# Two graph attention layers in one kernel: layer 1's first chunk takes its columns in two parts, and layer 0's last chunk is finished inside it

## The chip, the cores and the metric

The kernel runs on one core of one Trainium2 chip. The metric is the device time of one execution in microseconds (us), the median over several runs. The runs shown of the kernel before took 661.27, 662.31 and 663.01 us.

## The reference

```
Layer 0 (4096 items, 4096 entities, 64 features, adj 4096x4096, slope 0.2):
  score[i,j] = leaky_relu( (x W0 a0_src)[i] + (E W0 a0_dst)[j] )
  att = softmax_j( adj[i,j] > 0 ? score : -9e15 )
  x1  = layernorm( x + elu( att @ E + x ) )
Layer 1 (the same adj, slope 0.01):
  wh = x1 W1;  score[i,j] = leaky_relu( (wh a1_src)[i] + (wh a1_dst)[j] )
  att = softmax_j( adj[i,j] > 0 ? score : -1e9 )
  out = layernorm( x1 + att @ wh + bias )
```

Rows i of layer 0 are independent of each other. Each row of layer 1 needs x1 of all 4096 columns j: as the matrix that is summed, through its score t[j], and, as this kernel computes the softmax, through the row's largest t[j] over its edges.

## The kernel before, in words

The 4096 rows are 32 tiles of 128. Each layer goes through them in five chunks of 4, 8, 8, 8 and 4 tiles (`WIDTHS`), so there are ten chunks C = 0 to 9, and chunk 5 (`NC`) is layer 1's first. The adjacency is read once, turned into fp8 (`v`) during layer 0 and kept in SBUF.

Inside a chunk a loop runs over the 32 column tiles J, called steps here. A step with R tiles is made of: R TensorE matmuls of the tile of `v` with a diagonal matrix `D` of per-row numbers, into one of three PSUM buffers (L986); a term max(S, tau), which either VectorE adds afterwards (L816) or ScalarE writes before the matmuls (L605, a "seeded" step; `SEEDS` says how many a chunk has, as far as the buffer order allows); ScalarE's exponential into `Pm` (L613); two steps later TensorE's products into `acc` (L941 and, in layer 0, L948). Each engine has its own instruction list in program order, so what an engine waits for holds back all that stands behind it.

Beside its own steps a chunk does this work for others:

- VectorE takes the row maxima of the next chunk (`row_max`, L722): a product of `v` and `u_row` (the scores t of all columns, spread over the partitions) with a maximum, 2048 columns at a time, two for each tile. `diagonals` (L728 to L745) then makes the next chunk's `D` and `flag` from them, at step 30.
- The epilogue of the chunk before (`epilogue`, L379 to L437) runs on GpSimd: it adds the flag term (L398, L401), divides (L405), adds x (L408), in layer 0 applies elu (L411 to L417), normalizes (L425 to L430) and makes the products of the scores (L434, L435). VectorE gives the reciprocal (L441), the two sums (L753, L757) and the sums of the scores (L763, L765) at fixed steps (`AFTER_WIDE`, `AFTER_LAST`, `IN_LAYER_1`); ScalarE saves the accumulators (L543, L548), the projected rows (L560, L565, L567) and the exponential of elu (L573).
- The new scores go through TensorE (`turn_rows`), ScalarE (`save_rows`) and SyncE's queue to DRAM and back into `u_row` and `S_row`.

Between chunk 4 and chunk 5 (`LASTS`, `FIRSTS`) this flow is broken off. The maxima of chunk 5 are taken in four pieces for each tile (`early`): columns 0 to 1152, to 2304, to 3584 and the last 512. The first two pieces stand in chunk 4 from step 10 (`EARLY_J`), the third behind chunk 4's last step. Then the whole epilogue of chunk 4 runs on VectorE, the extremes of all t and s are taken over all partitions through TensorE (`ext_out`, `ext_max`, `ext_in`), the scalars and columns made from them (`t_scalars`, `s_scalars`), the last u is spread (`u_diagonals`, `spread_u`, `save_u`), the last four pieces are taken, and `diagonals(5)` releases chunk 5. Chunk 5 then takes all sixteen maxima of chunk 6, and `column_totals` at its step 1.

```python
users += [("sums", C - 1)] * (J == PROJECT)
if layer(C) == 0: users += [("rows", C - 1)] * (J == at("rows", C))
users += [("step", JT * C + J)]
```

This list hands out the three PSUM buffers in turn. A step is seeded only where the user three places before it is a step of the same chunk.

## Time and profile before

| | |
|---|---|
| median of 3 runs | 662.31 us |
| profiled execution: its time, its span | 661.77 us, 660.0 us |
| VectorE busy | 575.0 us (87%) |
| ScalarE busy | 516.2 us (78%) |
| TensorE matmuls busy | 515.8 us (78%) |
| GpSimd busy | 191.6 us (29%) |
| mean granted TensorE clock | 0.954 of 2.4 GHz |
| stretch of chunk 4, first step to last exponential | 320.5 to 366.5 us |
| from there to chunk 5's first matmul | 366.5 to 390.6 us |
| chunk 5, first matmul to chunk 6's diagonals written | 390.6 to 436.2 us |

In the rows, PE is TensorE, PEld its weight loads, DVE VectorE, ACT ScalarE, POOL GpSimd, SP SyncE (SPq its queue). A row of the timeline has its start, its duration, the engine, the line, the operation, output<-inputs, the count of merged instructions, and in brackets the idle time before it and who ended it. Durations of neighbours on one engine overlap a little, so the distance of two starts is the cost of an instruction in a row of equal ones.

### The profile page before, as it was taken

The page shows a single profiled execution, that of the slowest core. Times are in us where ns is not written, and L with a number is a line of the kernel's source. Part 1 is how long each engine was busy: PE and PEld are TensorE (multiplying, and loading weights), DVE is VectorE, ACT ScalarE, POOL GpSimd, SP SyncE. Part 2 cuts the span into 40 slices and gives each one's busy share as a digit, 9 for nine tenths or more (in the row PEclk, how much of TensorE's full clock was granted, in tenths as well). Part 3 has the DMA queues.
Part 4 walks back from the last instruction along what each step waited for, and adds up shares of the span by engine and source line. Part 5 has one row for each costly group of instructions (what it writes and reads, how often), then busy time and mean ns, then how long its engine had stood idle before and what let it go on. Part 6 is the DMA issues. An engine that isn't in the chain of part 4 may idle for free.

```text
span 660.0 us, 14220 instructions
## 1 busy us (share of the span) xinstructions
PE 515.8 (78%) x6038; PEld 230.8 (35%) x6039; DVE 575.0 (87%) x729; ACT 516.2 (78%) x592; POOL 191.6 (29%) x143
## 2 busy tenths in 40 slices
PE   1304779899989799999988318778897898899894
PEld 1202345343443344444454203233333233333341
DVE  3888998999999898888467889989998998899685
ACT  0855998899999996898676227979997899699673
POOL 0110000388028850672083000004311450232240
PEclk9999889899999899999998758999999999999998
DMA  7899885687478727430200000000000001000000
GB/s 165 319 360 334 280 285 210 241 288 257 180 242 291 250 94 287 132 126 2 73 3 18 1 32 1 1 33 1 2 9 33 1 1 33 1 1 18 1 17 9
DMA packets 18631, 76.46 MB, mean 116 GB/s; under 512 B 6552, under 2 KB 8776, under 8 KB 10376
## 3 DMA queue, kind: packets, MB, share of 16 engines
q1 hardware_dynamic: 17560, 74.63, 32.5%
q8 instruction: 47, 0.77, 0.5%
q0 software_dynamic: 256, 0.80, 0.4%
q10 hardware_dynamic: 752, 0.13, 0.1%
q14 instruction: 16, 0.13, 0.1%
HBM read 74.47 MB, written 1.09 MB: 114 GB/s over the span
## 4 chain that ended last, share of the span: by engine, by line
PE 31%; DVE 25%; ACT 20%; issue 14%; DMA 4%; POOL 3%; SPq 1%; POOLq 0%; ACTq 0%; DVEq 0%
PE acc L941 16%; ACT Pm L613 14%; DVE junk L722 12%; PE zps L986 9%; DVE zps L816 8%; PE acc L948 4%; DMA adj_in<-in_adj 4%; ACT zps L605 2%; ACT v L506 2%; SPq L350 1%; DVE v L701 1%; DVE tAB L697 1%; ACT u_row L522 1%; DVE tot L757 0%; DVE tot L753 0%
## 5 line engine op out<-in xcount | busy, mean ns | idle before, releaser
L613 ACT ACTIVATE Pm<-zps,ebias 128x1024 f32<-128x1024 f32 (+1 forms) x320 | 293.4, 933 | 82.6 <-DVE zps L816 68.3
L722 DVE CUSTOM_DVE_ANT_0 junk<-v,u_row 128x2048 int8<-128x2048 int8 (+3 forms) x136 | 304.6, 2261 | 2.0 <-ACT v L506 1.8
L986 PE MATMUL zps<-D,v 128*128 128x128 bf16 x2048 | 173.7, 224 | 56.1 <-DVE D L744 29.1
L986 PEld LDWEIGHTS zps<-D,v 128*128 128x128 fp8e4 x2048 | 118.7, 99 | 216.3 <-issue 87.3
L816 DVE SCALAR_TENSOR_TENSOR zps<-S_row,tau_col,zps 128x1024 f32<-128x1024 f32 (+1 forms) x136 | 142.0, 1050 | 50.6 <-PE zps L986 47.7
L605 ACT ACTIVATE zps<-S_row,ntau_col 128x1024 f32<-128x1024 f32 (+1 forms) x184 | 176.6, 960 | 5.4
L941 PE MATMUL acc<-Pm,X 128*32 128x512 f32 (+1 forms) x1280 | 145.5, 527 | 20.2 <-ACT Pm L613 17.8
L941 PE MATMUL acc<-Pm,VE 128*32 128x512 f32 (+1 forms) x1280 | 148.6, 538 | 8.5 <-ACT Pm L613 3.9
L398 POOL TENSOR_TENSOR tAB<-flag,totW 128x520 f32<-128x520 f32 (+1 forms) x8 | 10.3, 1287 | 282.5 <-issue 138.7
L948 PE MATMUL acc<-Pm,ones 128*32 128x256 f32 (+1 forms) x1280 | 87.8, 347 | 0.0
L948 PEld LDWEIGHTS acc<-Pm,ones 128*32 128x32 f32 x1280 | 43.1, 115 | 72.2 <-issue 62.7
L701 DVE TENSOR_SCALAR v<-adj_in 128x2048 fp8e4<-128x2048 int32 x44 | 62.7, 1428 | 1.0 <-DMA adj_in<-in_adj 1.0
L506 ACT ACTIVATE v<-adj_in,tanh_bias 128x2048 fp8e4<-128x2048 int32 x20 | 39.7, 2003 | 7.9 <-DMA adj_in<-in_adj 7.9
L941 PEld LDWEIGHTS acc<-Pm,X 128*32 128x32 f32 x1280 | 25.4, 108 | 42.4 <-ACT Pm L613 29.7
L941 PEld LDWEIGHTS acc<-Pm,VE 128*32 128x32 f32 x1280 | 25.8, 110 | 28.1 <-ACT Pm L613 11.6
L466 POOL TENSOR_SCALAR var<-tot 128x8 f32<-128x8 f32 (+1 forms) x10 | 7.7, 773 | 64.6 <-DVE tot L757 64.6
L405 POOL TENSOR_TENSOR o<-o,rden 128x512 f32<-128x512 f32 (+1 forms) x8 | 13.2, 1644 | 27.4 <-DVE rden L441 27.4
L401 POOL TENSOR_TENSOR o<-o,tAB 128x520 f32<-128x520 f32 (+1 forms) x8 | 13.5, 1687 | 25.8 <-ACT o L560 14.7
L467 POOL TENSOR_TENSOR rstd<-var,mhalf 128x8 f32<-128x8 f32 (+1 forms) x10 | 18.1, 1809 | 0.8
L887 PE MATMUL acc<-identf,ext 128*2 128x128 f32 (+2 forms) x3 | 1.1, 374 | 21.3 <-DVE ext L659 21.3
L506 ACT ACT_TABLE_LOAD x1 | 1.3, 1283 | 19.1 <-DMA adj_in<-in_adj 19.1
L425 POOL TENSOR_SCALAR mean<-tot 128x8 f32<-128x8 f32 (+1 forms) x8 | 6.4, 804 | 30.3 <-DVE tot L753 30.3
(147 smaller groups left out, 286.4 us busy)
## 6 DMA issues: line engine op xcount, KB each, us to landing
adj_in<-in_adj SPq DMA_DIRECT2D x64, 1024.0 KB, 5.6
S_row<-S_rows_scratch SPq DMA_DIRECT2D x5, 512.0 KB, 3.7
S_row<-S_rows_scratch SPq DMA_DIRECT2D x3, 256.0 KB, 3.1
u_row<-u_row_scratch SPq DMA_DIRECT2D x3, 256.0 KB, 3.5
out<-tAB SPq DMA_DIRECT2D x3, 256.0 KB, 2.6
S_row<-S_rows_scratch POOLq DMA_DIRECT2D x1, 512.0 KB, 11.1
S_row<-S_rows_scratch POOLq DMA_DIRECT2D x1, 256.0 KB, 8.0
out<-tAB SPq DMA_DIRECT2D x2, 128.0 KB, 2.0
```

Source lines behind the costliest of these rows:

```text
L401: ns.tensor_tensor(o[:, 0:n, :], o[:, 0:n, :], tA[:, 0:n, :], ALU.add).then_inc(flag_added, 1)
L405: link(ns.tensor_tensor(h, h, per_row(rden[:, 0:n]), ALU.mult))
L467: g.tensor_tensor(rstd[:, 0:R(C)], var[:, 0:R(C)], mhalf[:, 0:R(C)], ALU.pow).then_inc(rstd_done, 1)
L506: a.activation(v[:, H // 2, H % 2 * HALF:(H % 2 + 1) * HALF], adj_in[:, H % AB, :], ACT.Tanh, bias=tanh_bias[:, :], scale=40.0, saturate=F ...
L605: a.activation(zps[:, buf("step", n), 0:R(C) * P], S_row[:, C % 2, 0:R(C) * P], ACT.Relu, bias=ntau_col[:, n % JT:n % JT + 1]).then_inc(se ...
L613: a.activation(Pm[:, k % PB, 0:R(C) * P], zps[:, buf("step", k), 0:R(C) * P], ACT.Exp, bias=ebias[:, int(seeded(k)), J:J + 1])\
L701: d.tensor_scalar(v[:, H // 2, H % 2 * HALF:(H % 2 + 1) * HALF], adj_in[:, H % AB, :], 0.0, 0.5, ALU.is_gt, ALU.subtract, saturate=False). ...
L722: d.tensor_tensor_reduce(out=junk[:, at % 2, 0:cols.stop - cols.start], in0=v_bytes[:, rt, cols], in1=u_row[:, cols], scale=1.0, scalar=-3 ...
L816: d.scalar_tensor_tensor(z, S_row[:, C % 2, 0:R(C) * P], tau_col[:, J:J + 1], z, ALU.max, ALU.add).then_inc(z_done, 1)
L941: last = t.matmul(acc[s * F + f:s * F + f + G, 0, 0:w], V[:, f:f + G], Pm[:, k % PB, s * w:(s + 1) * w], start=first, stop=end)
L948: last = t.matmul(acc[q * G:(q + 1) * G, 1, 0:w], ones[:, :], Pm[:, k % PB, q * w:(q + 1) * w], start=first, stop=end)
L986: last = t.matmul(zps[:, buf("step", k), r * P:(r + 1) * P], v[:, chunks[C][1] + r, J * P:(J + 1) * P], D[:, C % 2, r, :], start=(r * P % ...
```

## The change

- Chunk 4 takes, from step 4 and one at each step, the first 2048 columns of chunk 6's maxima (8 pieces, with one of each tile) among two pieces of 1280 columns for each tile of chunk 5; at steps 25 to 28 come four pieces of columns 2560 to 3584 of chunk 5. Chunk 3's scores reach `u_row` within chunk 4, through `u_diagonals(3)` on VectorE, `spread_u` on TensorE (two matmuls of 512 columns) and `save_spread_u` on ScalarE, at steps 21 to 23. `diagonals(5)` stands at step 30 of chunk 4, from columns 0 to 3584 (`KNOWN` = 28 tiles) alone.
- Chunk 5 starts right behind chunk 4 with that D. Chunk 4's epilogue runs on GpSimd in chunk 5, its VectorE parts at steps 7, 11, 14 and 17. VectorE takes chunk 6's columns 2048 to 3584 at steps 1 to 16, `column_totals` at step 21, the last 512 columns of chunk 5 at steps 22 and 23, a second set of maxima, `D` and weights (`second_diagonals`) at step 24, and the last 512 columns of chunk 6 at steps 24 to 28. Steps 28 to 31 use the second `D` and sum into the second bank of `acc`.
- The two parts are projected with four matmuls and added with weights exp(least g - g) in GpSimd's epilogue of chunk 5 (two operations more).
- Extremes in layer 1 come from a bound, the norms of the score vectors, made in chunk 0 (`norms` at step 8, three VectorE operations; two on GpSimd; `bounds` at step 14, eight VectorE operations). The per-column arrays have one copy for each layer.
- The number of seeded steps asked for goes from 12 to 24 in chunk 4 and from 28 to 26 in chunk 5. With the new order of buffers VectorE adds the term in steps 0, 1, 2, 3, 5, 17, 23, 24 of chunk 4 (20 steps before) and 0, 1, 2, 5, 20, 21, 24, 27 of chunk 5 (4 steps before).

```diff
-SEEDS = ((29, 28, 28, 16, 12), (28, 18, 18, 10, 0))
+SEEDS = ((29, 28, 28, 16, 24), (26, 18, 18, 10, 0))
-    EARLY_J = 10
+    EARLY_J = 4
+    IN_FIRST = dict(elu=9, sums=11, squares=14, scores=17, rows=19, maxima=22, second=24, totals=21)
+    KNOWN = JT - WIDTHS[0][-1]
+    PART = WIDTHS[1][0]
+    SPREAD = (NC - 2, NC - 1)
...
+            if C == NC:
+                first_spread = rows(SPREAD[0]).start
+                ends = [0, first_spread // 2, first_spread, KNOWN * P, N]
+            elif C == NC + 1:
+                ends = [0, QW, KNOWN * P, N]
+            else:
+                ends = [0, QW, N]
...
+            if C == NC - 1:
+                early = [(NC + 1, r, 0) for r in range(R(NC + 1))]
+                for q in range(2):
+                    for r in range(R(NC)):
+                        early.insert(3 * (q * R(NC) + r) // 2, (NC, r, q))
+                n = len(early)
+                late = [(NC, r, 2) for r in range(R(NC))]
+                return [piece for i, piece in enumerate(early) if EARLY_J + i * 17 // n == J] + \
+                       [piece for i, piece in enumerate(late) if at("rows", C) + 3 + i == J]
+            if C == NC:
+                n = R(nxt)
+                return [(nxt, r, 1) for r in range(n) if 1 + r * 18 // n == J] + \
+                       [(NC, r, 3) for r in range(R(NC)) if at("maxima", C) + r // 2 == J] + \
+                       [(nxt, r, 2) for r in range(n) if at("second", C) + r * 5 // n == J]
...
+            if C == NC:
+                eng.wait_ge(weights_done, 1)
+                link(ns.tensor_tensor(o[:, 0:2 * n, :], o[:, 0:2 * n, :],
+                                      part_weight[:, :].unsqueeze(2).broadcast_to([P, 2 * n, F1]), ALU.mult))
+                link(ns.tensor_tensor(o[:, 0:n, :], o[:, 0:n, :], o[:, n:2 * n, :], ALU.add))
...
+            def save_spread_u(C):
+                act.wait_ge(uspread_done, JT // GT + C - SPREAD[0] + 1)
+                act.wait_ge(max_done, 2 * JT)
+                a.activation(u_row[:, rows(C)], zps[:, buf("u", C), 0:R(C) * P], ACT.Copy).then_inc(u_saved, 1)
...
+            def norms():
+                link(d.tensor_tensor(wsq, wbc[:, 2:4, :], wbc[:, 2:4, :], ALU.mult))
+                link(d.tensor_reduce(norm2[:, :], wsq, AX.X, ALU.add))
+                d.tensor_scalar(norm2[:, :], norm2[:, :], 1.01 * F, 1.0, ALU.mult, ALU.add).then_inc(norm2_done, 1)
+            def bounds():
+                dve.wait_ge(bound_done, 1)
+                g = bound[:, 1:2], bound[:, 1:2], bound[:, 0:1]
+                link(d.tensor_scalar(uoff[:, 1:2], bound[:, 1:2], 1.0, None, ALU.add))
+                t_scalars(1, g)
+                s_scalars(1, g)
...
+            def second_diagonals():
+                row_terms(NC, slice(len(segments(NC)) - 1, len(segments(NC))))
+                write_diagonals(NC, PART)
+                link(d.tensor_copy(g_parts[:, 1, :], g8[:, 0:PART]))
+                link(d.tensor_tensor(um_known[:, :], um_known[:, :], um8[:, 0:PART], ALU.max))
+                write_flags(NC, um_known[:, :])
+                link(d.tensor_tensor(g_least[:, :], g_parts[:, 0, :], g_parts[:, 1, :], ALU.min))
+                for part in range(2):
+                    last = d.tensor_tensor(part_weight[:, part * PART:(part + 1) * PART], g_least[:, :],
+                                           g_parts[:, part, :], ALU.subtract)
+                last.then_inc(parts_done, 1)
...
-                if C == NC - 1:
-                    for n in range((Q - 2) * R(NC), (Q - 1) * R(NC)):
-                        row_max(NC, n, n % R(NC), n // R(NC))
-                    epilogue(dve, d, link, C, sums, squares, None, scores)
-                    dve.wait_ge(uS_ready, NC + 1)
-                    ext_out(EXT_BOTH)
-                    u_diagonals(uS[:, 0, 0:R(C)], R(C))
-                    ext_max(EXT_BOTH)
-                    ext_in(EXT_BOTH)
-                    t_scalars(1)
-                    s_scalars(1)
-                    for n in range((Q - 1) * R(NC), Q * R(NC)):
-                        row_max(NC, n, n % R(NC), n // R(NC))
-                    diagonals(NC)
...
-                first, end = J == 0, J == JT - 1
+                second = C == NC and J >= KNOWN
+                first, end = J == KNOWN * second, J == JT - 1 or (C == NC and J == KNOWN - 1)
...
+                    if second and J == KNOWN:
+                        pe.wait_ge(D_ready, diagonals_of(C) + 1)
```

## Rows read from the trace of the kernel before

**Rows 1.** The page: busy time, share of the span and instructions of each engine.

```profile
PE 515.8 (78%) x6038; PEld 230.8 (35%) x6039; DVE 575.0 (87%) x729; ACT 516.2 (78%) x592; POOL 191.6 (29%) x143
```

**Rows 2.** Busy time by stretch: start:end, length, each engine's busy us, clock, DMA.

```profile
318.00:367.30 49.30, 43.92 (x718) 24.49 (x714) 31.55 (x50) 32.64 (x54) 20.37 (x17) 0.97 0.04 13
367.30:390.60 23.30, 2.46 (x22) 1.59 (x15) 19.67 (x67) 2.35 (x8) 1.21 (x2) 0.56 0.06 23
390.60:436.20 45.60, 32.79 (x363) 13.14 (x364) 44.56 (x52) 37.73 (x60) 0.00 (x0) 0.89 0.01 1
```

**Rows 3.** Timeline: chunk 4's last exponentials, chunk 5's first weights, chunk 6's diagonals.

```profile
365.28 1.26 ACT L613 ACTIVATE Pm<-zps,ebias 128x512 f32<-128x512 f32 x2 [0.22 <-DVE zps L816]
...
390.60 0.77 PEld L986 LDWEIGHTS zps<-D,v 128*128 128x128 fp8e4 x8 [7.32 <-DVE D L744]
...
434.78 1.39 DVE L744 TENSOR_SCALAR D<-identb,g 128x128 bf16<-128x128 bf16 x8
```

**Rows 4.** Timeline of VectorE: two neighbouring maxima of 512 columns, two of 2048.

```profile
385.67 0.69 DVE L722 CUSTOM_DVE_ANT_0 junk<-v,u_row 128x512 int8<-128x512 int8 x1
386.28 0.69 DVE L722 CUSTOM_DVE_ANT_0 junk<-v,u_row 128x512 int8<-128x512 int8 x1
...
396.35 2.28 DVE L722 CUSTOM_DVE_ANT_0 junk<-v,u_row 128x2048 int8<-128x2048 int8 x1
398.56 2.29 DVE L722 CUSTOM_DVE_ANT_0 junk<-v,u_row 128x2048 int8<-128x2048 int8 x1
```

**Rows 5.** Timeline of ScalarE in chunk 5, one seeded step to the next.

```profile
410.02 0.69 ACT L605 ACTIVATE zps<-S_row,ntau_col 128x512 f32<-128x512 f32 x1
410.65 0.67 ACT L613 ACTIVATE Pm<-zps,ebias 128x512 f32<-128x512 f32 x1
411.35 0.69 ACT L605 ACTIVATE zps<-S_row,ntau_col 128x512 f32<-128x512 f32 x1
```

**Rows 6.** Timeline of chunk 4: step 5's term, then the epilogue of chunk 3.

```profile
330.23 0.75 DVE L816 SCALAR_TENSOR_TENSOR zps<-S_row,tau_col,zps 128x512 f32<-128x512 f32 x1 [0.72 <-PE zps L986]
...
331.22 0.20 DVE L441 RECIPROCAL rden<-o 128x8 f32<-128x8 f32 x1 [0.23 <-POOL o L401]
...
332.62 1.28 POOL L408 TENSOR_TENSOR tAB<-o,X 128x512 f32<-128x512 f32 x1
...
350.84 1.18 POOL L435 TENSOR_TENSOR tAB<-X,wbc 128x512 f32<-128x512 f32 x1
```

**Rows 7.** Timeline of VectorE and GpSimd in chunk 2, the same two engines' instructions interleaved.

```profile
202.08 3.22 POOL L408 TENSOR_TENSOR tAB<-o,X 128x512 f32<-128x512 f32 x1
...
204.08 2.30 DVE L701 TENSOR_SCALAR v<-adj_in 128x2048 fp8e4<-128x2048 int32 x1
205.38 1.47 POOL L411 TENSOR_SCALAR tAB<-tAB 128x512 f32<-128x512 f32 x1
206.30 2.69 DVE L722 CUSTOM_DVE_ANT_0 junk<-v,u_row 128x2048 int8<-128x2048 int8 x1
206.94 3.10 POOL L413 TENSOR_TENSOR tAB<-tAB 128x512 f32<-128x512 f32 x1
```

**Rows 8.** Groups by line and shape: totals, u's diagonals, a one-element operation; busy, mean ns.

```profile
L697 DVE TENSOR_REDUCE tAB<-X 128x64 f32<-128x2048 f32 x1 | 3.8, 3785 | 0.0
...
L748 DVE TENSOR_TENSOR D<-identb,uS 128x512 bf16<-128x512 bf16 x1 | 0.7, 684 | 0.0
...
L688 DVE TENSOR_SCALAR Alo<-g 128x1 f32<-128x1 f32 x2 | 0.3, 154 | 0.1
```

**Rows 9.** Busy time by stretch, columns as in rows 2: most of chunk 0.

```profile
66.00:99.00 33.00, 24.60 (x362) 12.92 (x363) 32.62 (x31) 32.53 (x43) 0.00 (x0) 0.87 0.81 282
```

**Rows 10.** Timeline of TensorE in chunk 4, after a wait and later.

```profile
353.59 0.63 PE L986 MATMUL zps<-D,v 128*128 128x128 bf16 x4
...
355.59 0.61 PE L986 MATMUL zps<-D,v 128*128 128x128 bf16 x4
...
357.14 0.40 PE L986 MATMUL zps<-D,v 128*128 128x128 bf16 x4
```

More of the change, by code:

```diff
@@ L54, in build @@
     AFTER_WIDE = dict(elu=11, sums=14, squares=18, scores=24, rows=26)
-    AFTER_LAST = dict(elu=10, sums=13, squares=17, scores=21, rows=22)
+    IN_LAST = dict(elu=10, sums=13, squares=17, scores=21, rows=22)
+    IN_FIRST = dict(elu=9, sums=11, squares=14, scores=17, rows=19, maxima=22, second=24, totals=21)
     IN_LAYER_1 = dict(sums=14, squares=19)
@@ L182, in at @@
         def at(what, C):
-            return (IN_LAYER_1 if layer(C) else AFTER_LAST if C == NC - 1 else AFTER_WIDE)[what]
+            table = IN_FIRST if C == NC else IN_LAYER_1 if layer(C) else IN_LAST if C == NC - 1 else AFTER_WIDE
+            return table.get(what)
         def R(C):
@@ L194, in written, with segments @@
         def written(event):
-            return 32 * min(event, NC - 1) + 16 * (event == NC)
-        def early(q):
-            n = chunks[NC - 1][1]
-            if q == Q - 1:
-                return slice(n * P, N)
-            return slice(q * n // (Q - 1) * P, (q + 1) * n // (Q - 1) * P)
-        def u_of(q):
-            return [c for c in range(NC) if early(q).start < rows(c).stop and rows(c).start < early(q).stop]
+            return 32 * min(event, SPREAD[0]) + 16 * max(event - SPREAD[0], 0)
+        def segments(C):
+            if C == NC:
[5 more added lines that the diff above has]
+                ends = [0, QW, N]
+            return [slice(a, b) for a, b in zip(ends, ends[1:])]
+        TOTALS_IN = (0, NC)
+        TOTALS_AT = (1, IN_FIRST["totals"])
         users = []
@@ L232, in wait_buf @@
                              "totals W": totW_saved, "u": u_saved}[what],
[L233 removed]
+                            {"rows": number + 2, "u": JT // GT + number - SPREAD[0] + 1}.get(what, number + 1))
         seeded_steps = set()
@@ L712, in row_max @@
                     dve.wait_ge(u_saved, (q + 1) * QW // (GT * P))
-                if C == NC:
-                    cols = early(q)
-                    for c in u_of(q):
-                        if c < NC - 1:
-                            dve.wait_ge(u_landed[c], 16)
-                        else:
-                            dve.wait_ge(u_saved, JT // GT + 1)
+                if C in (NC, NC + 1):
+                    for c in range(NC):
+                        if cols.start < rows(c).stop and rows(c).start < cols.stop:
+                            if c in SPREAD:
+                                dve.wait_ge(u_saved, JT // GT + c - SPREAD[0] + 1)
+                            else:
+                                dve.wait_ge(u_landed[c], 16)
                 if at >= 2:
@@ L739, in diagonals, with write_diagonals, write_flags @@
+            def write_diagonals(C, first):
+                for r in range(R(C)):
+                    last = d.tensor_scalar(D[:, C % 2, first + r, :], identb[:, :], g8[:, r:r + 1], None, ALU.mult)
+                last.then_inc(D_ready, 1)
+            def write_flags(C, um8_):
                 if C >= 2:
                     dve.wait_ge(flag_added, C - 1)
+                link(d.tensor_scalar(flag[:, C % 2, 0:R(C)], um8_, 0.0, 1.0, ALU.is_lt, ALU.mult))
+            def diagonals(C):
+                row_terms(C, slice(0, len(segments(C)) - (C == NC)))
+                if C >= 2:
@@ L810, in _ @@
                             squares(C - 1)
-                        if layer(C) == 0 and J == at("scores", C):
+                        if J == at("scores", C):
                             scores(C - 1)
+                            if C - 1 in SPREAD:
+                                cols = slice(0 if C == NC - 1 else KNOWN, xcols(C - 1).stop)
+                                u_diagonals(C - 1)
+                                t_columns(1, cols)
+                                s_columns(1, cols)
+                    elif J == 8:
+                        norms()
+                    elif J == 14:
+                        bounds()
                     if not seeded(k):
```

327 lines of the change are left out of this document (179 added, 148 removed).

## Prediction

> **What bounds the kernel now.** I read the page first, then the busy time by stretch, then the timeline around the change. The page shows no engine above 87% [rows 1], so each stage has its own limit. Three stretches matter [rows 2]. In chunk 4 no engine but the matmuls comes near its full time: VectorE is busy 31.6 of 49.3 us. Between the layers, 23.3 us, VectorE works 19.7 us nearly alone. In chunk 5 VectorE is busy 44.6 of 45.6 us, with chunk 6's sixteen maxima and everything behind them, while ScalarE has 37.7. The marks of my sum are: chunk 4's last exponential ends at 366.5, chunk 5 begins at 390.6 (24 us later), chunk 6's diagonals are written at 434.78 + 1.39 = 436.2 [rows 3]. From chunk 6 on I take the kernel as unchanged, so the question is when those diagonals come.
>
> **Prices.** A maximum costs 0.61 us for 512 columns and 2.21 us for 2048, start to start [rows 4], so 1.04 ns a column and 0.08 fixed: 1.41 for 1280, 1.68 for 1536, 1.14 for 1024. A seeded step of four tiles costs ScalarE 1.33 us, 0.69 the seed and 0.64 the exponential [rows 5].
>
> **Chunk 4 after the change.** I anchor at step 5, whose term VectorE finishes at 330.95 [rows 6]; the steps before it are alike. Up to step 21 VectorE then has 7 maxima of 1280 (9.9) and 8 of 2048 (17.7), the reciprocal (0.2), two sums for chunk 3 (1.3), the term of step 17 (0.7) and the scores (1.6): 31.4 us, and no room in it. It used to have 4 short maxima here and the rest free.
>
> Beside it GpSimd runs chunk 3's epilogue, and here lies the term that decides. In chunk 2 both were busy, and the rows show them taking turns [rows 7]: GpSimd's addition (L408) begins at 202.08 and lasts 3.22, where it lasts 1.28 in chunk 4 [rows 6]; VectorE's conversion that begins at 204.08 ends only after it; L411 ends 0.5 after the conversion; the maximum of 206.30 takes 2.69 instead of 2.28 and ends before L413 does. A maximum and a GpSimd operation wait for each other's end. So while VectorE has maxima without a break, each wide GpSimd operation adds its own lone time to VectorE's row. Up to the scores there are nine tensor operations at about 1.15 (rows 6 have 1.28 and 1.18), three short ones at 0.5 (what L411 took after the conversion's end, rows 7), and one of 0.2: 12.0 us. (This agrees with the Trainium skill, "SBUF — State Buffer", on the shared port pair: an exclusive lock, held for the whole instruction, between GpSimd and a VectorE operation with two SBUF inputs. By that rule the change moves two epilogues into stretches filled with such maxima.) The bounds for this term are 2.3 us, what is left when only the epilogue's own chain is waited for (it took 331.4 to 352.0 with few maxima beside it, rows 6), and 15, if the power and the reciprocal are delayed too. I take 12, since chunk 2 is the stretch most like it.
>
> Scores are then ready at 330.95 + 31.4 + 12.0 = 374.3. The diagonals of u for eight tiles, two of rows 8's 0.68, give 375.6; the spread and step 22's matmuls about 0.7: the exponential of step 22 begins at 376.3. From there ScalarE has ten exponentials (6.4), seven seeds (4.8) and the two saves of rows and u (1.3): 12.5 us, and some 0.3 of waiting for steps 23 and 24, so chunk 4 ends at 389.1 where it ended at 366.5. VectorE's four late maxima (4.6) and `diagonals(5)` (2.6) are done at 387.5, just under that cover. So the gap of 24 us goes, but nearly all of it comes back within chunk 4.
>
> **Chunk 5.** ScalarE has 32 exponentials (20.5), 24 seeds (16.6), and saves, elu, totals and weights (3.0): 40.1 us. It becomes the bound. On top come waits: about 1 at the start for chunk 4's last product; 0.5 at step 20 for the saved rows; 2.6 at step 22, where TensorE waits for `column_totals` of 3.79 us [rows 8] that begins only after step 21's term (the same wait stands at step 2 now, with nothing else gained); 3.0 at step 27, whose term stands behind `second_diagonals` (3.3) and five maxima of 512 (3.1), 6.4 us, against 3.4 us that ScalarE needs from step 24. That is 47.2 us. Chunk 4's epilogue, half as wide, takes turns with the maxima in the same way; following it, the scores stand at 414.5 and step 19 waits 1.6 us for them. Chunk 6's last pieces and its diagonals (1.8 and 3.0 after step 27's term) end together with the chunk. Chunk 6's diagonals are ready at 389.1 + 47.2 + 1.6 = 437.9 instead of 436.2: +1.7 us.
>
> **Chunk 0 and the rest.** VectorE is busy 32.6 of 33.0 us in chunk 0 [rows 9], so the eleven small operations of `norms` and `bounds` are paid in full: three at 0.27 and eight at 0.19 (0.154 of rows 8 and the gap of a chained one), 2.3 us; the bounds are 1.7 and 3. Three small operations leave the start: -0.4. GpSimd's two operations more in chunk 5's epilogue (about 2 us) and the two matmuls more (0.2) lie ahead of a reciprocal that comes several us later: nothing. Two loads of scores are issued without the old waits, and S of chunk 6 no longer follows chunk 4's rows: nothing. TensorE's clock: after a wait of 2.4 us the tile's four matmuls took 0.63 instead of 0.40 us for some 3 us [rows 10]; the granted clock was 0.56 between the layers, that is mostly 1.2 GHz, and that loss goes, but VectorE covered it; new waits at steps 17 and 22 of chunk 4 (15 us and 4 us by the sum above) bring it back. I put +0.5, with 0 to 6.7 as bounds.
>
> Sum: 1.7 + 2.3 - 0.4 + 0.5 = +4.1 us on the profiled 661.8: 665.9. The median shown is 0.5 above the profiled execution; with rounding I forecast **666.0 us**, half a per cent slower.
>
> **Rivals.**
> 1. *Faster: the turns don't add up.* If GpSimd gets its work done inside VectorE's waits and the maxima keep their pace, chunk 4 loses 9.7 of the 12 us and step 19 of chunk 5 its 1.6: 666.0 - 11.3 = 654.7. For it: in chunk 4 now the whole epilogue takes 20 us, less than VectorE's 31. Against it: every pair in rows 7. It decides as soon as less than about 6 of the 12 us is paid. Chance 0.27.
> 2. *ScalarE packs chunk 5.* If VectorE runs far enough ahead that the waits at steps 22 and 27 vanish (5.6 us): 660.4. Against it: both stand behind terms that TensorE must release first. Chance 0.11, about half of it faster.
> 3. *TensorE becomes the bound.* If the clock stays at 1.2 GHz after the 15 us wait at step 17, a step of layer 0 costs TensorE 2.00 us, the distance of the first two of rows 10, and ScalarE 1.33: 0.67 more in each of ten steps, 6.7 us, 672. Against it: the third of those rows, under 4 us after the first, is at full pace again. Chance 0.12.
> 4. *Chunk 5 does not start early.* The margin of `diagonals(5)` is 1.6 us; if the late maxima come 4 us later, chunk 5 starts late and the sum is about 669; or something small I have not seen. Chance 0.05.
>
> (The Trainium skill, "TensorE: Matmul & The Clock Gate", calls the cost of such ramps under one per cent of a kernel; that would fit the forecast as well as rival 3 and changes no number.)
>
> **Numbers.** The forecast case has 0.45, most of it between 662 and 670, a quarter of it within 0.3% of the time before. A measurement of this kernel can tell about 0.3% (2 us) from no change. Faster: 0.27 + 0.06 = 0.33. Slower: 0.34 + 0.12 + 0.03 = 0.49. The rest, 0.18, is no change. The range must hold rival 1 and most of rival 3: 654 to 673. The likeliest case alone gives 662 to 670.
>
> **What would show it.** Chunk 4's stretch grows from 46 to about 68 us, with VectorE busy over 95% up to its step 21 and ScalarE idle there before steps 17 and 22. The maxima of 2048 columns in it take about 3 us each where GpSimd works, and GpSimd's L405 to L435 stretches from 21 us to about 40. Chunk 5 starts within 1 us of chunk 4's last exponential and takes 48 to 49 us, ScalarE busy over 80%, waits before steps 22 and 27. Chunk 0 is 2 us longer. The forecast is wrong if the maxima in chunk 4 keep 2.3 us, or if chunk 6's diagonals are ready before 433.

## The result and the profile after

| | before | after |
|---|---|---|
| median | 662.14 us (4 runs, 661.27 to 663.01) | 669.76 us (4 runs, 667.17 to 671.59) |
| ratio to before, 95% interval | | 1.0126 [1.0101, 1.015] |
| profiled execution, span | 661.77, 660.0 us | 670.46, 668.6 us |

The change makes the kernel 7.6 us slower; 3.9 were forecast (666.0 us). A second measurement of the same kernel (`after_again`, below) gives 1.0105 [1.008, 1.013]. The 0.6% of the forecast lies below both intervals. The profiled executions differ by 8.7 us, and the sums below are made against that.

The page of the changed kernel, its busy line and the granted TensorE clock in 40 slices of 16.7 us:

```profile
PE 524.9 (79%) x6039; PEld 233.7 (35%) x6041; DVE 576.0 (86%) x739; ACT 522.4 (78%) x601; POOL 230.4 (34%) x162
...
PEclk9999889899999999999977697579999989999997
```

Against [rows 1], VectorE has 1.0 us more, ScalarE 6.2 and GpSimd 38.8: the epilogue of chunk 4 is now on GpSimd, and that of chunk 3 lasts longer there for the same work. TensorE's 9.1 us more of matmul time, for nearly the same count, is a lower clock: it shows in slices 21 to 27, which are 334 to 451 us, chunks 4 and 5.

I use one mark for each chunk, the end of the `D` that releases the next one: D(4), D(5), D(6). Before, they stand at 318.73, 390.55 and 436.17 us (the third in [rows 3]):

```profile
317.99 0.74 DVE L744 TENSOR_SCALAR D<-identb,g 128x128 bf16<-128x128 bf16 x4
...
389.81 0.74 DVE L744 TENSOR_SCALAR D<-identb,g 128x128 bf16<-128x128 bf16 x4
```

The last two of the changed kernel, from the timeline of VectorE:

```profile
387.78 0.73 DVE L826 TENSOR_SCALAR D<-identb,g 128x128 bf16<-128x128 bf16 x4
...
443.12 1.39 DVE L826 TENSOR_SCALAR D<-identb,g 128x128 bf16<-128x128 bf16 x8
```

| us | before | after | difference | forecast |
|---|---|---|---|---|
| start to D(4) | 318.73 | 320.26 | +1.5 | +1.9 |
| D(4) to D(5), chunk 4 (before: and the gap) | 71.8 | 68.25 | -3.6 | -3.0 |
| D(5) to D(6), chunk 5 | 45.6 | 56.0 | +10.4 | +4.8 |
| D(6) to the end of the span | 223.8 | 224.1 | +0.3 | 0 |
| outside the span | 1.8 | 1.9 | +0.1 | 0 |
| clock, forecast as a term by itself | | | in the rows above | +0.5 |

(661.77 + 8.7 = 670.46; the forecast column adds up to 4.2, with rounding its 4.1.) All that is missing lies in one row, chunk 5.

How far one trace can be trusted differs by row. In the other traces with the same instructions up to there, D(4) stands between 318.75 and 321.06 us; D(4) to D(5) takes 67.3 to 68.25, D(6) to the end 223.7 to 225.8. D(5) to D(6) repeats best, with 55.8 to 56.0 in three traces. So the first and the fourth row are known to 1 or 2 us only, chunk 4 to about 1, and chunk 5, on which the argument rests, to a few tenths.

The busy time of chunk 4 in the changed kernel (two stretches), and chunk 5's, columns as in [rows 2]:

```profile
320.30:366.50 46.20, 31.29 (x443) 16.41 (x444) 37.50 (x38) 26.33 (x44) 27.83 (x16) 0.86 0.02 4
366.50:388.50 22.00, 15.40 (x220) 8.14 (x214) 17.03 (x36) 12.63 (x21) 6.29 (x2) 0.74 0.00 1
389.00:444.50 55.50, 40.98 (x427) 16.69 (x428) 39.91 (x93) 39.76 (x69) 17.22 (x17) 0.77 0.05 16
```

ScalarE's 39.8 us in chunk 5 are the 40.1 of the forecast. What is too small there is the waiting, 14.7 us where I had 8.7. The waits of ScalarE in that chunk: instruction that waits, what it waits for, total, times, longest.

```profile
ACT Pm L682 <- PE zps L1105: 7.0, 3, 3.3
ACT Pm L682 <- DVE zps L940: 6.1, 5, 2.6
ACT o L636 <- POOL tAB L452: 1.4, 1, 1.4
ACT tAB L598 <- PE acc L1062: 0.2, 1, 0.2
```

Where they stand, from ScalarE's timeline (steps 19, 20, 22, 23, 24, 27; idle time before the instruction in brackets):

```profile
420.54 0.69 ACT L682 ACTIVATE Pm<-zps,ebias 128x512 f32<-128x512 f32 x1 [3.07 <-PE zps L1105]
...
422.88 0.69 ACT L682 ACTIVATE Pm<-zps,ebias 128x512 f32<-128x512 f32 x1 [1.03 <-DVE zps L940]
...
429.10 0.69 ACT L682 ACTIVATE Pm<-zps,ebias 128x512 f32<-128x512 f32 x1 [3.26 <-PE zps L1105]
...
430.65 0.69 ACT L682 ACTIVATE Pm<-zps,ebias 128x512 f32<-128x512 f32 x1 [0.71 <-PE zps L1105]
...
433.00 0.69 ACT L682 ACTIVATE Pm<-zps,ebias 128x512 f32<-128x512 f32 x1 [0.93 <-DVE zps L940]
...
439.68 0.69 ACT L682 ACTIVATE Pm<-zps,ebias 128x512 f32<-128x512 f32 x1 [2.56 <-DVE zps L940]
```

Against the forecast: start 1.8 (1.0), the exponential of elu 1.35 (nothing), step 19 3.1 (1.6), step 20 1.0 (0.5), steps 22 and 23 4.0 (2.6), step 24 0.9 (nothing), step 27 2.6 (3.0). No single stall was overlooked; six of the seven are longer or new.

### The profile page after: what moved, and what is told of

It is laid out like the page before. It is cut to its first block and busy times, and to the rows that moved or that the text cites. A ratio compares the mean times of both kernels' runs of the same rounds, so it can differ in the third digit from the quotient of the medians.

```text
span 668.6 us, 14296 instructions
## 1 busy us (share of the span) xinstructions
PE 524.9 (79%) x6039; PEld 233.7 (35%) x6041; DVE 576.0 (86%) x739; ACT 522.4 (78%) x601; POOL 230.4 (34%) x162
## 5 line engine op out<-in xcount | busy, mean ns | idle before, releaser
L806 DVE CUSTOM_DVE_ANT_0 junk<-v,u_row 128x2048 int8<-128x2048 int8 (+3 forms) x144 | 313.7, 2201 | 3.1 <-ACT v L548 2.7
L1105 PE MATMUL zps<-D,v 128*128 128x128 bf16 x2048 | 176.7, 227 | 57.0 <-ACT zps L674 26.1
L1105 PEld LDWEIGHTS zps<-D,v 128*128 128x128 fp8e4 x2048 | 120.3, 100 | 219.5 <-ACT zps L674 90.1
L674 ACT ACTIVATE zps<-S_row,ntau_col 128x1024 f32<-128x1024 f32 (+1 forms) x192 | 182.2, 949 | 5.5
L940 DVE SCALAR_TENSOR_TENSOR zps<-S_row,tau_col,zps 128x1024 f32<-128x1024 f32 (+1 forms) x128 | 136.3, 1069 | 52.6 <-PE zps L1105 49.8
L1055 PE MATMUL acc<-Pm,X 128*32 128x512 f32 (+1 forms) x1280 | 149.9, 542 | 18.9 <-ACT Pm L682 16.1
L1055 PE MATMUL acc<-Pm,VE 128*32 128x512 f32 (+1 forms) x1280 | 150.6, 544 | 16.7 <-ACT Pm L682 10.4
L1055 PEld LDWEIGHTS acc<-Pm,X 128*32 128x32 f32 x1280 | 26.0, 111 | 41.1 <-ACT Pm L682 25.9
L446 POOL TENSOR_TENSOR o<-o,rden 128x512 f32<-128x512 f32 (+1 forms) x9 | 16.3, 1815 | 31.6 <-DVE rden L480 31.6
L466 POOL TENSOR_SCALAR mean<-tot 128x8 f32<-128x8 f32 (+1 forms) x9 | 9.2, 1025 | 30.8 <-DVE tot L868 30.8
L449 POOL TENSOR_TENSOR tAB<-o,X 128x512 f32<-128x512 f32 (+1 forms) x9 | 16.3, 1807 | 0.7
```

Of the source, the lines that this page charges most:

```text
L446: link(ns.tensor_tensor(h, h, per_row(rden[:, 0:n]), ALU.mult))
L449: link(ns.tensor_tensor(tBf, h, xs, ALU.add))
L674: a.activation(zps[:, buf("step", n), 0:R(C) * P], S_row[:, C % 2, 0:R(C) * P], ACT.Relu, bias=ntau_col[:, layer(C), n % JT:n % JT + 1]).t ...
L806: d.tensor_tensor_reduce(out=junk[:, at % 2, 0:cols.stop - cols.start], in0=v_bytes[:, rt, cols], in1=u_row[:, cols], scale=1.0, scalar=-3 ...
L940: d.scalar_tensor_tensor(z, S_row[:, C % 2, 0:R(C) * P], tau_col[:, layer(C), J:J + 1], z, ALU.max, ALU.add).then_inc(z_done, 1)
L1055: last = t.matmul(acc[s * F + f:s * F + f + G, int(second), 0:w], V[:, f:f + G], Pm[:, k % PB, s * w:(s + 1) * w], start=first, stop=end)
```

## Experiments

The releaser named in a wait is only its last link, so each disputed price was taken away by itself. In the expectations A is the forecast's main case (the turns of GpSimd and VectorE are paid) and B its first rival (VectorE's own queue fills chunk 4). C is the lower clock of TensorE in chunk 5. D is where something stands in VectorE's queue there: `column_totals`, and in `v1_scores_early` the scores. The diffs are against the changed kernel, but for `bounds_alone`.

**`epi3_narrow`, the price of GpSimd's turns in chunk 4.** GpSimd's epilogue of chunk 3 works on 2 of 64 features: this leaves out the rest of chunk 3's output, of its scores and its normalization, whose variance is taken as 1. Its instructions, their order and their waits stay.

```diff
-            b3 = [P, n, F]
+            f2 = 2 if C in (3,) else F
+            b3 = [P, n, f2]
...
-            h, tAf, tBf = o[:, 0:n, 0:F], tA[:, 0:n, 0:F], tB[:, 0:n, :]
+            h, tAf, tBf = o[:, 0:n, 0:f2], tA[:, 0:n, 0:f2], tB[:, 0:n, 0:f2]
```

> The changed kernel, but GpSimd's wide operations of the epilogue of chunk 3 (run in chunk 4) work on 2 of the 64 features, so chunk 3's rows of x1 are not the reference's. VectorE, ScalarE and TensorE have the same instructions. Theory A (VectorE's maxima and GpSimd's operations take turns, and that is what fills chunk 4): the scores of chunk 3, ready at about 374 us now, come 9 to 10 us earlier, the maxima of 2048 columns in chunk 4 go from about 3.1 us back to 2.3, and the kernel takes 660 to 662 us instead of 669.8. Theory B (VectorE's own queue of 31 us of work is what fills chunk 4, GpSimd hides): less than 2 us.

Measured: 659.48 us against 661.73, ratio 0.9964 [0.9946, 0.9982]. D(4) to D(5) falls from 68.25 to 57.8 us, by 10.5 (by 9.5 from the shortest trace of the same chunk 4, 67.3); D(5) to D(6) stays at 55.8. This is how the two engines stand in the changed kernel, after the reciprocal:

```profile
336.48 2.19 POOL L446 TENSOR_TENSOR o<-o,rden 128x512 f32<-128x512 f32 x1 [3.77 <-DVE rden L480]
337.70 2.32 DVE L806 CUSTOM_DVE_ANT_0 junk<-v,u_row 128x1280 int8<-128x1280 int8 x1
338.74 2.40 POOL L449 TENSOR_TENSOR tAB<-o,X 128x512 f32<-128x512 f32 x1
339.95 3.34 DVE L806 CUSTOM_DVE_ANT_0 junk<-v,u_row 128x2048 int8<-128x2048 int8 x1
341.23 2.53 POOL L452 TENSOR_SCALAR tAB<-tAB 128x512 f32<-128x512 f32 x1
```

and in `epi3_narrow`, at the same steps:

```profile
335.26 1.36 POOL L448 TENSOR_TENSOR o<-o,rden 128x16 f32<-128x16 f32 x1 [4.68 <-DVE rden L482]
336.47 1.50 DVE L809 CUSTOM_DVE_ANT_0 junk<-v,u_row 128x1280 int8<-128x1280 int8 x1
336.70 1.35 POOL L451 TENSOR_TENSOR tAB<-o,X 128x16 f32<-128x16 f32 x1
337.90 2.30 DVE L809 CUSTOM_DVE_ANT_0 junk<-v,u_row 128x2048 int8<-128x2048 int8 x1
338.15 2.12 POOL L454 TENSOR_SCALAR tAB<-tAB 128x16 f32<-128x16 f32 x1
```

Read ends, not starts. Above, the maximum of 337.70 and the GpSimd operation of 338.74 overlap in the records, yet the maximum of 1280 takes 2.32 us instead of 1.48, and the one of 2048 takes 3.34 instead of 2.30. Below, the maxima have their lone time, but an operation on 16 elements for each partition lasts 1.35 to 2.12 us, just to the end of the maximum beside it. So in these rows a GpSimd operation waits for the maximum under way, whatever its size, and then costs the next maximum nearly its own lone time. The price is about 0.2 us less than that lone time: the three maxima behind L446, L449 and L452 are 0.84, 1.04 and 0.40 us longer, where the same operations take 1.04, 1.28 and 0.61 in the kernel before, with no maximum beside them. Tiny ones cost next to nothing. (The Trainium skill, "SBUF — State Buffer", section "Who interferes with whom", says of the shared port pair that the lock is exclusive and held for the whole instruction; these rows agree.) Rival 1 of the forecast is out.

The 10.5 us are not all turns. From the end of step 5's term to the end of the sums for the scores VectorE takes 41.1 us in the changed kernel (332.53 to 373.58) and 31.4 here (331.46 to 362.88). Of these 9.6 us, 7.7 are nine longer maxima, and 1.9 are two longer waits of VectorE for what its sums read. Behind the scores `epi3_narrow` is 0.9 us shorter as well; there TensorE comes back to full pace 3.4 us after step 22's matmuls begin, and in the changed kernel after 5.6.

**`epi4_narrow`, the same for chunk 4's epilogue in chunk 5.** The same edit with `C in (4,)`; it leaves out the same part of chunk 4's results.

> The changed kernel, but GpSimd's wide operations of the epilogue of chunk 4 (run in chunk 5) work on 2 of the 64 features, so chunk 4's rows of x1 are not the reference's. Theory A (the turns with the maxima hold chunk 4's scores and with them step 19 of chunk 5): the waits of 1.4 us for elu and 3.1 us before step 19's exponential go, and with them the fall of the TensorE clock that follows the first: 3 to 5 us less than 669.8. Theory C (the excess in chunk 5 is the clock after the waits at steps 22 and 27, which this leaves) or D (it is where column_totals stands): at most 1.5 us less.

Measured: 665.68 us, ratio 1.0057 [1.0034, 1.0079]; D(5) to D(6) 51.4 us. The waits of elu and of step 19 fall to 0.21 and 0.49 us. The others stay: 2.73 at step 22, 0.71 at 23, 0.82 at 24, 2.56 at 27. They have a cause of their own. But the granted clock of the chunk is 0.94 now instead of 0.77, so a part of what the lower clock cost has gone with the waits.

**`fill5`, the clock.** TensorE multiplies constants into a bank of `acc` that is not in use at that time, at four steps of chunk 5 ahead of which it waits. The result is untouched.

```diff
+        FILL = {11: 24, 19: 48, 22: 48, 29: 40}
...
+                    if C == NC and J in FILL:
+                        for _ in range(FILL[J]):
+                            t.matmul(acc[:, 1, 3 * P:4 * P], onesb[:, :], identb[:, :], start=True, stop=True)
```

> The changed kernel with idle TensorE time filled in chunk 5: 24, 48, 48 and 40 matmuls of 128 columns into an unused part of acc, ahead of the waits of steps 11, 19, 22 and 29; nothing reads them. Theory C (chunk 5's waits are lengthened because TensorE comes out of each at the lower of its two clock levels): the granted clock of chunk 5 rises from 0.77 to over 0.9 and the kernel gets 2 to 4 us faster than 669.8. Theory A or D: the clock rises and the time stays within 1 us, as ScalarE and VectorE set the pace.

Measured: 666.66 us, ratio 1.0077 [1.0055, 1.01]; D(5) to D(6) 53.1 us, 2.9 less than without the filler. The busy time of chunk 5 in this kernel, and ScalarE's waits for `zps` in it:

```profile
389.50:441.90 52.40, 43.09 (x588) 23.27 (x580) 39.96 (x93) 39.31 (x69) 17.23 (x17) 1.00 0.06 18
```

```profile
ACT Pm L682 <- DVE zps L940: 5.2, 5, 2.6
ACT Pm L682 <- PE zps L1110: 5.2, 2, 2.7
```

The clock column is 1.00 where the changed kernel has 0.77. This is what the lower clock was, from TensorE's timeline of the changed kernel, behind the waits for elu's exponential, for the scores and for `column_totals`:

```profile
405.73 0.61 PE L1105 MATMUL zps<-D,v 128*128 128x128 bf16 x4 [1.71 <-ACT zps L674]
406.33 1.08 PE L1055 MATMUL acc<-Pm,X 128*32 128x256 f32 x8
407.35 0.61 PE L1105 MATMUL zps<-D,v 128*128 128x128 bf16 x4
...
412.01 0.40 PE L1105 MATMUL zps<-D,v 128*128 128x128 bf16 x4
...
418.67 0.27 PE L977 MATMUL zps<-identf,uS 128*4 128x128 f32 x1 [2.39 <-DVE uS L883]
419.87 0.64 PE L1105 MATMUL zps<-D,v 128*128 128x128 bf16 x4 [0.93 <-DVE D L863]
...
428.14 0.37 PE L1012 MATMUL zps<-ones,tAB 128*64 128x1 f32 x2 [3.53 <-DVE tAB L779]
...
428.99 1.08 PE L1055 MATMUL acc<-Pm,X 128*32 128x256 f32 x8
```

and of `fill5`, the first of these places:

```profile
404.20 1.51 PE L1090 MATMUL acc<-identb,onesb 128*128 128x128 bf16 x24
405.97 0.40 PE L1110 MATMUL zps<-D,v 128*128 128x128 bf16 x4 [0.26 <-ACT zps L674]
406.58 0.64 PE L1057 MATMUL acc<-Pm,X 128*32 128x256 f32 x8 [0.21 <-ACT Pm L682]
```

After a wait of 1.7 us a step (from 405.73 to 407.35) costs TensorE 1.62 us where ScalarE needs 1.33 [rows 5], for some 6 us: 0.64 and 0.40 become 1.08 and 0.61, and the granted clock from 405.7 to 412.0 is 0.50, the lower of the two levels, 1.2 instead of 2.4 GHz. It is 1.00 from 412.0 to 418.6 and 0.51 from 419.8 to 432.8, behind the waits for the scores (2.4 and 0.9 us, with one matmul between) and for `column_totals` (3.5 us).

Only the second of these stretches is paid for. In the first, ScalarE keeps its 1.33 us from step to step and waits for nothing until step 19:

```profile
408.27 0.67 ACT L682 ACTIVATE Pm<-zps,ebias 128x512 f32<-128x512 f32 x1
...
409.60 0.67 ACT L682 ACTIVATE Pm<-zps,ebias 128x512 f32<-128x512 f32 x1
```

The filler takes 0.4 us out of the wait at step 19, 0.2 at step 20, and 0.7 each at steps 22, 23 and 24. That is nearly all of the 2.9. Those are the steps whose matmuls stand at or just behind a wait of TensorE.

**`totals_early`, the wait for `column_totals` at step 22.** The sum of the columns moves ahead of step 21's term, behind the sums of the scores.

```diff
+                            if C == NC:
+                                column_totals(1)
...
-                    if C in TOTALS_IN and J == TOTALS_AT[layer(C)]:
+                    if C == 0 and J == TOTALS_AT[layer(C)]:
```

> The changed kernel with VectorE's column_totals of layer 1 moved from behind step 21's term to behind the score columns of step 17, where VectorE now waits 1.9 us for step 20; TensorE's and ScalarE's parts stay at steps 22 to 26. Theory D (the wait of 3.3 us before step 22's exponential comes from the 3.8 us reduction standing in VectorE's queue behind a term): that wait goes, 1.5 to 2 us come back before step 20's term, and the kernel takes 1.5 to 3 us less than 669.8, the more the clock no longer falls there. Theory A: the same sign, under 1 us.

Measured: 666.95 us, ratio 1.0081 [1.006, 1.0102]; D(5) to D(6) 53.0 us. The wait before step 22 is gone, the one before step 20 is 2.75 us instead of 1.03, as the sum now stands ahead of that term. The gain in the median is 2.8 us.

**`after_again`**, the changed kernel once more, beside the next three.

> The changed kernel itself, timed on the same chip as the kernels beside it: 667 to 671.6 us as in its first runs, 1.0 to 1.5% over the kernel before.

Measured: 669.73 us against 662.75, ratio 1.0105 [1.008, 1.013].

**`move4` and `move8`, less beside GpSimd in chunk 4.** Four, or all eight, of the maxima of 2048 columns for chunk 6 go to chunk 5. Of `move4`:

```diff
-                early = [(NC + 1, r, 0) for r in range(R(NC + 1))]
+                early = [(NC + 1, r, 0) for r in range(4)]
...
-                return [(nxt, r, 1) for r in range(n) if 1 + r * 18 // n == J] + \
+                first = [(nxt, r, 1) for r in range(n)]
+                for i in range(4):
+                    first.insert(3 * i + 2, (nxt, 4 + i, 0))
+                return [piece for i, piece in enumerate(first) if 1 + i * 18 // len(first) == J] + \
```

> The changed kernel with four of the eight 2048-column maxima of chunk 6 moved from chunk 4 back into chunk 5, spread over its steps 1 to 18. Theory A+B (chunk 4 is VectorE's queue plus GpSimd's turns in series, so every maximum taken out of it shortens it in full; chunk 5's VectorE is idle 15.6 us of 55.5): chunk 4 gets 8 to 9 us shorter, chunk 5 4 to 6 us longer, in all 3 to 5 us less than the changed kernel. Rival (the work only changes places, chunk 5's chain of epilogue and scores grows by what is put ahead of it): chunk 5 grows by 8 to 10 us and the time stays.

> The changed kernel with all eight 2048-column maxima of chunk 6 in chunk 5, as in the kernel before; chunk 4 has only chunk 5's own maxima. Theory A+B: chunk 4 gets 14 to 17 us shorter, its scores now held by the epilogue's own chain; chunk 5 is filled by VectorE (57 us of work and the turns) and grows by 8 to 12 us; in all 3 to 8 us less than the changed kernel, about the time of the kernel before. Rival: chunk 5 grows by the whole 17.7 us and the turns on top, slower than the changed kernel.

| us | D(4) to D(5) | D(5) to D(6) | sum | median, ratio |
|---|---|---|---|---|
| changed kernel | 68.25 | 56.0 | 124.3 | 669.73, 1.0105 |
| `move4` | 59.8 | 60.9 | 120.7 | 667.58, 1.0076 [1.0056, 1.0096] |
| `move8` | 50.4 | 69.5 | 120.0 | 666.57, 1.0062 [1.0041, 1.0082] |

The marks of the changed kernel are those of its first trace; `after_again` has 68.2 and 55.8. Each maximum moved takes 2.1 to 2.2 us out of chunk 4 (8.5 for four, 17.9 for eight), its whole lone time. So chunk 4 is bound by VectorE's row as far as these eight go. It brings 1.2 to 1.7 into chunk 5 (4.9, 13.5): that chunk takes in nearly half of the first four maxima (4.9 us for 8.8 of work) and hardly anything of the last four (8.6 for 8.8). The medians gain 2.2 and 3.2 us, less than the 3 to 5 expected of `move4` and at the low end of the 3 to 8 expected of `move8`.

**`tf_move4`**, `move4`, `totals_early` and `fill5` together.

> The edits of totals_early, fill5 and move4 together. If their gains over the changed kernel are of different places (2.8 and 3.1 us measured in the first two, 3 to 5 expected of the third) they add up to 7 to 10 us: 659 to 662 us, level with the kernel before or a little faster. If column_totals and the filled TensorE time gain from the same wait at step 22, the sum is 2 us less.

Measured: 666.89 us, ratio 1.007 [1.0049, 1.009]; D(5) to D(6) 60.8, no better than `move4`'s 60.9. The gains don't add. ScalarE's waits in the chunk add up to 19.8 us in `move4` and to 19.7 here, though the granted clock rises from 0.80 to 0.94: with the four maxima there, the repairs only move the waits. Which engine holds them was not tested by itself; VectorE is busy for 49.1 of the 60.8 us.

**`bounds_alone`, the chunk 0 term.** The kernel before, with eleven operations as small as those of `norms` and `bounds` in chunk 0 of VectorE.

```diff
+                    if C == 0 and J == 8:
+                        link(d.tensor_tensor(wsq[:, :, :], wbc[:, 2:4, :], wbc[:, 2:4, :], ALU.mult))
...
+                    if C == 0 and J == 14:
+                        for i in range(8):
+                            link(d.tensor_scalar(scr[:, i:i + 1], norm2[:, 0:1], 1.0, None, ALU.add))
```

> The kernel before with eleven small VectorE operations added in chunk 0, three at step 8 and eight at step 14, of the shapes of the changed kernel's norms and bounds; their results are not used. If VectorE's row in chunk 0 is paid in full to the end: 2.0 to 2.4 us over the kernel before. If chunk 1 gives back what it gave back in the changed kernel's trace (chunk 0 was 2.4 us longer there, chunk 1 1.4 us shorter): about 1 us, hard to tell from none.

Measured: 661.91 us against 661.17, ratio 1.0012 [0.9999, 1.0026], not told from no change. D(1) is 2.0 us later (its instruction starts at 107.77 instead of 105.75), D(2) only 0.4 (178.94, 178.50), and D(6) is where it was (434.70, 434.78). Chunk 0 pays for them and the next chunks give back most of it; what is left is at most the 1.7 us that the interval allows.

**`v1_scores_early`**: the epilogue's parts of chunk 5 one or two steps earlier, chunk 6's maxima placed around them by hand, the totals as in `totals_early`. **`v2_one_late`**: besides, one of the eight maxima for chunk 6 is left to chunk 4's end. **`v2_fill`**: besides, filler matmuls at two steps of chunk 5.

```diff
-    IN_FIRST = dict(elu=9, sums=11, squares=14, scores=17, rows=19, maxima=22, second=24, totals=21)
+    IN_FIRST = dict(elu=8, sums=10, squares=12, scores=15, rows=17, maxima=20, second=22, totals=23)
...
-                return [(nxt, r, 1) for r in range(n) if 1 + r * 18 // n == J] + \
+                return [(nxt, r, 1) for r in range(n) if (1, 3, 5, 8, 13, 16, 25, 29)[r] == J] + \
```

> The changed kernel with chunk 5 in another order: chunk 4's sums, squares and scores at steps 10, 12 and 15 instead of 11, 14 and 17, only five instead of eight maxima of 1536 columns ahead of the scores and two of them behind step 24, the rows at step 17, the rest of the maxima at steps 20 to 29, column_totals right behind the scores. Theory D (everything behind chunk 4's scores is one chain of 27 us in the changed kernel, in move4 and in move8 alike, and what stands ahead of them in VectorE's queue delays it with GpSimd's turns): the scores come 3 to 5 us earlier and chunk 6's diagonals 6 to 8 us, 662 to 664 us. Theory C (the clock): within 2 us of totals_early, 667.

> v1_scores_early, and one of the eight 2048-column maxima of chunk 6 in chunk 4 taken from ahead of chunk 3's scores to behind them, where VectorE waits 2.7 us for step 23. Theory A+B (chunk 4 is VectorE's queue up to the scores, in full): 2.2 us less than v1_scores_early, one turn less with GpSimd at most. Rival: chunk 5's start hangs on diagonals(5), behind the same work, and less than 1 us is gained.

> v2_one_late with 24 and 40 matmuls of 128 columns ahead of steps 10 and 17 of chunk 5, where TensorE waits for elu and for the scores. Theory C: the clock of chunk 5 stays up and 1 to 3 us go. If v2's waits are short enough that the clock hardly falls, within 1 us.

Measured: 668.95, 667.64 and 666.65 us, ratios 1.0129 [1.0109, 1.0149], 1.01 [1.0084, 1.0116] and 1.0097 [1.0081, 1.0114]. In `v1_scores_early` the scores come 25.7 us after D(5) instead of 29.8, and the chunk takes 55.2 instead of 56.0; `totals_early`, with the totals at the same place and the scores late, took 53.0. 662 to 664 us were expected. The idea that late scores hold chunk 5 up fell with this run: the waits went elsewhere.

```profile
419.75 0.69 ACT L682 ACTIVATE Pm<-zps,ebias 128x512 f32<-128x512 f32 x1 [4.26 <-DVE zps L942]
432.57 0.69 ACT L682 ACTIVATE Pm<-zps,ebias 128x512 f32<-128x512 f32 x1 [3.40 <-DVE zps L942]
```

The first waits for a term that stands behind the totals' 3.8 us and a maximum of 1536 columns on VectorE, the second for one behind `second_diagonals` and eight maxima. `v2_one_late` has 65.6 us in chunk 4 where `v1_scores_early` has 67.3: 1.7 less, against 2.2 expected, with about 1 us between traces of one chunk 4. Its chunk 5 takes 55.6. `v2_fill` has that same 55.6, and a clock of 0.91 instead of 0.88.

**`epi4_fill` and `epi34_fill`, do the two causes add?** `epi4_narrow` with filler at three steps, and the same with chunk 3's epilogue narrow too. They leave out what those kernels do.

```diff
+            f2 = 2 if C in (4,) else F
...
+        FILL = {19: 16, 22: 48, 29: 40}
```

> epi4_narrow and filled TensorE waits together (16, 48 and 40 matmuls ahead of steps 19, 22 and 29 of chunk 5; chunk 4's rows of x1 are not the reference's). The two gains over the changed kernel were 4.1 and 3.1 us. If they are of different places (the epilogue's turns ahead of step 19, the clock behind it) the sum is 6 to 7 us, 663 us, and from diagonals(5) to chunk 6's diagonals it takes 49 to 50 us, as forecast: the excess is then settled as these two. If the epilogue's gain was itself the clock's, about 665.5.

> The same with the epilogue of chunk 3 on 2 features too (rows of chunks 3 and 4 of x1 are not the reference's). If the turns in chunk 4 are independent of what happens in chunk 5, the 10.3 us of epi3_narrow come off in full: 652.5 to 654 us.

Measured: 663.73 and 653.55 us against 660.79, ratios 1.0044 [1.003, 1.0057] and 0.9895 [0.9877, 0.9914]. D(5) to D(6) is 49.8 us in both, as forecast, and D(4) to D(5) is 67.8 and 58.6: what is paid in chunk 4 is independent of chunk 5. Inside chunk 5 the two causes overlap. Alone they gave 4.6 us (`epi4_narrow`) and 2.9 (`fill5`), together 6.2 instead of 7.5. With the narrow epilogue the waits at steps 19 and 20 are 0.49 and 0.80 us with the filler and without it, so what the clock cost at these steps was brought about by the epilogue's lateness. The chunk 5 of `epi4_fill` from its `D` to the next, and its two ends:

```profile
387.30:437.10 49.80, 40.21 (x535) 20.41 (x534) 39.13 (x93) 40.07 (x70) 11.34 (x17) 1.00 0.06 19
```

```profile
386.54 0.74 DVE L829 TENSOR_SCALAR D<-identb,g 128x128 bf16<-128x128 bf16 x4
...
435.73 1.39 DVE L829 TENSOR_SCALAR D<-identb,g 128x128 bf16<-128x128 bf16 x8
```

## Why the prediction was half right

**What held.** The direction, and the mechanism that it rested on. The 24 us gap between the layers went, and nearly all of it came back inside chunk 4, because GpSimd's epilogue and VectorE's row of maxima take turns. That term was put at 12.0 us, from three pairs of rows in chunk 2 [rows 7]; taken away, it gives back 10.5 us (`epi3_narrow`), with `epi34_fill` against `epi4_fill` 9.1 us between the marks and 10.2 in the median. The scores were forecast for 374.3, or 375.8 with the later start; they came at 373.6:

```profile
371.69 0.68 DVE L878 TENSOR_REDUCE s_col<-tAB 128x8 f32<-128x512 f32 x1
372.89 0.69 DVE L880 TENSOR_REDUCE t_col<-tAB 128x8 f32<-128x512 f32 x1 [0.53 <-POOL tAB L476]
```

and in `epi3_narrow`:

```profile
362.19 0.69 DVE L883 TENSOR_REDUCE t_col<-tAB 128x8 f32<-128x512 f32 x1
```

The 31.4 us of VectorE's own work up to there came out as they were put, but the turns cost 9.6 and not 12.0, 1.9 of it in waits for sums, since a turn costs a maximum about 0.2 us less than GpSimd's lone time. From the scores to D(5) it took 14.9 us where 13.2 were forecast. That chunk 4 as a whole came within 0.6 us of the forecast is thus in part two errors that cancel, and luck.

Two of its own signs are there too: ScalarE is idle for 9.4 us before step 17 and for 7.4 before step 22,

```profile
363.36 0.69 ACT L682 ACTIVATE Pm<-zps,ebias 128x512 f32<-128x512 f32 x1 [9.35 <-DVE zps L940]
...
376.81 0.69 ACT L682 ACTIVATE Pm<-zps,ebias 128x512 f32<-128x512 f32 x1 [7.42 <-PE zps L1105]
```

16.8 us together, where 15 and 4 were named; the prediction doesn't show how it comes to these two. Chunk 5 starts right behind chunk 4, and the maxima of 2048 columns take 3.1 to 3.3 us where GpSimd works. From step 5's term to the sums for the scores VectorE is busy 37.4 of 39.2 us, 95%:

```profile
332.50:371.70 39.20, 22.27 (x323) 11.59 (x320) 37.42 (x36) 21.38 (x33) 30.88 (x16) 0.82 0.01 1
```

**Chunk 0** was forecast at +2.3 and took +2.4 us, but as "paid in full" it was wrong: chunk 1 gave 1.4 of it back, and in `bounds_alone` nothing of it is seen at D(6). With 0.5 us more at the start (forecast -0.4) the sum of the row came out near the forecast, for the wrong reasons, and the row is uncertain by 1 or 2 us.

**The step that failed is "On top come waits" in chunk 5.** From mark to mark it had 50.4 us (47.2 and 1.6, and the 1.6 by which D(5) lay ahead of chunk 4's end), 48.8 without the term for step 19; 56.0 were measured. ScalarE's 40.1 us of work came out right; of the terms that come on top, three were too small:

- "TensorE's clock [...] I put +0.5" measured 2.9 us (56.0 to 53.1 in `fill5`). The bounds given, 0 to 6.7, held it. I had looked for the clock behind the two long waits of chunk 4. Most of it was paid in chunk 5, at steps 19 to 24: there TensorE comes out of its waits for the scores and for `column_totals` at the lower level, and ScalarE waits for exactly those matmuls. The sum had waits at steps 19 and 22, and put nothing of its own for the slow matmuls behind them, which [rows 10] show. Rival 3 had the lower clock, but not the price that was paid: by it every step would cost the excess of TensorE's step over ScalarE's 1.33 us, and behind elu's wait 1.62 against 1.33 cost ScalarE nothing for some 6 us.
- "Step 19 waits 1.6 us for them": the width of chunk 4's epilogue costs 3.3 us (53.1 to 49.8, `fill5` to `epi4_fill`), in elu's wait and step 19's. How much of it is turns, and how much the lone time of the wide operations in a chain that is itself waited for, is not separated. I had counted what GpSimd does to VectorE. In chunk 5 it is GpSimd's own chain that is late, and VectorE delays it. Two operations of it in the changed kernel, of which the second works on 4 numbers for each partition, with the maximum beside that one:

```profile
399.92 2.04 POOL L446 TENSOR_TENSOR o<-o,rden 128x256 f32<-128x256 f32 x1 [2.20 <-DVE rden L480]
...
407.80 1.75 DVE L806 CUSTOM_DVE_ANT_0 junk<-v,u_row 128x1536 int8<-128x1536 int8 x1
407.97 1.63 POOL L466 TENSOR_SCALAR mean<-tot 128x4 f32<-128x4 f32 x1 [0.54 <-DVE tot L868]
```

  Each waits for the end of a maximum of 1536 columns (1.75 us). The narrow kernels keep that part of the waiting, so 3.3 is no upper bound for what the turns cost in chunk 5.
- The rest, about 1.0 us (49.8 in `epi4_fill`, where 48.8 was forecast), is about the 0.8 by which the waits at the start, 1.13, 0.46 and 0.24, exceed the 1.0 that I had. I did not test it by itself.

So the row's 5.6 us are 2.9 for the clock (0.5 of it forecast in a row of its own), 3.3 less 1.6, and 1.0. The split depends on the order in which the causes are taken away: with the epilogue first it is 4.6 less 1.6 for the epilogue and 1.6 for the clock.

**What stays open.** Whether an order of chunk 5's work exists in which the change gains. Six orders were tried. Those with the whole computation end at 666.6 to 668.95 us, all slower than the kernel before, and no version with it beats that. `epi34_fill` (653.55) is 1% faster than the kernel before, but it leaves out nearly all the wide work of two epilogues and holds the clock with filler. It shows about how much is at stake; whether there is one was not tried. Nor was filler ahead of the wait for the scores in chunk 4, behind which the granted clock is 0.50 from 376 to 379 us.

## What to carry to other kernels

Moving an epilogue to an idle engine is free only if that engine's instructions don't take turns with the busy one's: look for two interleaved instructions that each last to the other's end, put each turn at nearly the lone time of the other instruction, and price both directions, the wide operations' cost to the busy engine and the tiny operations' wait for it. When a sum has a wait for an engine that was itself idle, take the work directly behind that wait at the lower clock; a lower rate elsewhere may cost nothing (here 1.62 us a step against ScalarE's 1.33 for 6 us did not). And take single repairs as upper bounds, and two that act on the same waits as less than their sum: here a clock held, totals moved and maxima moved gave 2 to 3 us each and not more together.
